# The channel mix's squared ReLU wholly on ScalarE, in a macaron RWKV layer

## The chip, the cores and the metric

The kernel runs on one core of one Trainium2 chip. The metric is the device time of one execution in microseconds. Its engines work side by side, each through a list of its own in order: TensorE (PE: matrix products, with PEld for the loading of weights), VectorE (DVE), ScalarE (ACT), GpSimd (POOL) and SyncE (SP, which here issues all transfers). They wait for each other through semaphores.

## What is computed

One layer on 2048 tokens of 256 features, float32, in three stages with residuals:

```python
x = x + 0.5 * ffn(layernorm(x))          # stage A: gated MLP, width 688
x = x + rwkv(layernorm(x))               # stage B (time mix) and M (channel mix)
x = x + 0.5 * ffn(layernorm(x))          # stage C: the same MLP again

ffn(x):  silu(x @ lut[gate_idx].T) * (x @ lut[up_idx].T) @ lut[down_idx].T   # weights drawn from 16 values
rwkv(x): xn = ln1(x); xx = shift(xn)     # one token back
         k, v, r = three mixes of xn and xx, times Wk, Wv, Wr
         x = x + (sigmoid(r) * wkv(k, v)) @ Wo.T      # wkv: a recurrence over the tokens
         xn2 = ln2(x); ck, cr = two mixes of xn2 and its shift
         h = square(relu(ck @ Wck.T))                 # width 1024: the step in question
         return x + sigmoid(cr @ Wcr.T) * (h @ Wcv.T)
```

## The kernel before

The tokens go through in eight chunks of 256 (`NC` = 8, `CT` = 256). Features lie on the partitions for the products with weights, tokens for the normalisations; TensorE transposes between the two. Large products are made of three float32r products: each operand is split into a rounded part (`_hi`, by a cast on ScalarE) and the residue (`_lo`, by a subtraction on VectorE or GpSimd), and hi by hi, hi by lo and lo by hi are added. The 256-wide weights `w_sq` (`Wk`, `Wv`, `Wr`, `Wo`, `Wcr`) are used in plain float32.

**The start.** The MLP's weights come as indices into a table of 16 values. For each of nine slices (`ORDER`), VectorE takes single bits of the indices (`bit`, `take_mask`), ScalarE and GpSimd make eight leaves from the lowest bit (`leaves_of`), and VectorE chooses among them in three levels (`choose`). ScalarE then casts the slice (`weight_hi`) and VectorE takes the residue (`weight_lo`). Beside this, TensorE runs stage A for the first four chunks (`EARLY`) slice by slice: `early_gate_up(k, q)` for half q of them, `early_down(k, c)` per chunk.

**The rest** is a software pipeline. Stage A of the four later chunks runs two chunks ahead of the time mix (`AHEAD`), the channel mix M one behind, stage C two behind. In chunk-iteration `it` the names are b = it (time mix), c = it - 1 (channel mix), f = it - 2 (stage C), d = it - 3 (output). On every engine the order of the pieces is written out by hand; iterations 3 to 6 use that engine's `steady(it)`, everything else stands as a list of calls.

**The channel mix.** `ck(c, g, it)` (TensorE, g = 0 to 3) writes 256 of the 1024 hidden features of 256 tokens, a 128x512 tile, to a bank of PSUM. `relu(c, g, it)` (ScalarE, line 886) takes ReLU from the bank to `sil`. `relu_square(c, g, it)` (VectorE, line 1253) multiplies `sil` by the bank into `hval`, which is the square of the ReLU. `hidden_hi` (ScalarE, line 733) casts `hval` to `hid_hi`, `hidden_lo` (GpSimd, line 1761) takes the residue, and `cv(c, g)` (TensorE) multiplies both by `Wcv`. Four banks `gu` are shared by M, C and A tiles (`BANKS`), two buffers of `sil` and `hval` also (`SLOTS`). `wait_slot(engine, slots, tile, it, done)` finds the tile that last used a place and waits until `done` says that it is free: `product_of` (VectorE's product is made), `lo_of` (GpSimd has taken the residue).

**Other pieces that the text names.** `time_mix(b, j)`, `att_out(b)` and `cr(c)` are TensorE's products with `w_sq`; `transposes(k, c)` write `bankT`. `wkv_state`, `wkv_scans`, `wkv_new`, `wkv_old`, `wkv_sum`, `wkv_sigmoid`, `wkv_reciprocal`, `wkv_ratio` are VectorE's recurrence; its ratio (line 1314) is what `att_out` multiplies. `wkv_exps(b, j)` (lines 838 to 849), `sigmoid_exp` (854), `tanh`, `silu` (878), `normalise` (810), `affine` (824), `z_hi` and `cmk_hi` (casts) are ScalarE's; so are `decay()` and the single small Exp activations on `warm`, which have the table of Exp loaded. `rsqrt` and `rsqrt_double` (statistics, to line 1748), `normed` (1785), `both`, `denominator` and `down_lo` are GpSimd's. `tail_lo` is a small cast for `w_tail` that the late down product of stage A waits for.

## Time and profile before

| | us |
|---|---|
| median of 3 runs | 429.55 (429.3 to 429.56) |
| the profiled execution | 429.1 |
| its span, first to last instruction | 427.3 |
| TensorE / VectorE / ScalarE / GpSimd busy | 381.7 / 323.3 / 290.0 / 200.6 |
| mean granted TensorE clock | 0.976 |

The span is what the trace covers; 1.8 us lie around it. Busy times overlap between engines. A timeline names each piece by its start, its length, its engine and line, its operation, the tile it writes and those it reads; in brackets stands how long the engine was idle before it, and on whom it waited. Pieces of the same kind that follow each other are merged, with their count.

### The profile page before, as it was taken

The page shows a single profiled execution, that of the slowest core. Times are in us where ns is not written, and L with a number is a line of the kernel's source. Part 1 is how long each engine was busy: PE and PEld are TensorE (multiplying, and loading weights), DVE is VectorE, ACT ScalarE, POOL GpSimd, SP SyncE. Part 2 cuts the span into 40 slices and gives each one's busy share as a digit, 9 for nine tenths or more (in the row PEclk, how much of TensorE's full clock was granted, in tenths as well). Part 3 has the DMA queues.
Part 4 walks back from the last instruction along what each step waited for, and adds up shares of the span by engine and source line. Part 5 has one row for each costly group of instructions (what it writes and reads, how often), then busy time and mean ns, then how long its engine had stood idle before and what let it go on. Part 6 is the DMA issues. An engine that isn't in the chain of part 4 may idle for free. (4 is left out here: it accounts for less than half of the span.)

```text
span 427.3 us, 7557 instructions
## 1 busy us (share of the span) xinstructions
PE 381.7 (89%) x2644; PEld 352.4 (82%) x2644; DVE 323.3 (76%) x586; ACT 290.0 (68%) x518; POOL 200.6 (47%) x284
## 2 busy tenths in 40 slices
PE   0259899997993999999999999999999999999986
PEld 0237688687982789999999999999999999999975
DVE  4889997643848679688889979979979988754322
ACT  5999977554799286488397487577677668455423
POOL 5400000166583545646357566575574654745513
PEclk9997999999997699999999999999999999999999
DMA  7900003020000000000000000000000000000000
GB/s 212 302 6 1 2 0 118 7 74 2 2 0 0 2 1 2 2 0 2 0 27 2 2 26 2 1 17 11 1 2 25 2 2 26 2 2 25 2 26 25
DMA packets 10245, 10.21 MB, mean 24 GB/s; under 512 B 1456, under 2 KB 8800, under 8 KB 10208
## 3 DMA queue, kind: packets, MB, share of 16 engines
q1 hardware_dynamic: 10208, 9.74, 7.3%
q8 instruction: 21, 0.34, 0.3%
q14 instruction: 16, 0.13, 0.1%
HBM read 7.64 MB, written 2.10 MB: 23 GB/s over the span
## 5 line engine op out<-in xcount | busy, mean ns | idle before, releaser
L1761 POOL TENSOR_TENSOR hid_lo<-hval,hid_hi 128x512 fp32r<-128x512 f32 x56 | 75.5, 1360 | 47.9 <-ACT hid_hi L733 47.9
L396 PE MATMUL gu<-z_hi,w_gu_hi 128*128 128x256 f32 (+1 forms) x264 | 68.3, 290 | 2.8 <-ACT z_hi L733 2.4
L396 PE MATMUL gu<-z_hi,w_gu_lo 128*128 128x256 f32 (+1 forms) x264 | 65.2, 279 | 0.0
L733 ACT CAST hid_hi<-hval 128x512 fp32r<-128x512 f32 x68 | 41.9, 617 | 29.1 <-DVE hval L1253 15.8
L396 PEld LDWEIGHTS gu<-z_hi,w_gu_hi 128*128 128x128 f32 (+1 forms) x264 | 49.3, 187 | 4.0 <-issue 2.8
L743 ACT ACTIVATE leaf<-bits,lutb,lutd 128x512 f32<-128x512 int32 (+1 forms) x69 | 48.2, 771 | 3.9 <-DVE bits L1154 3.2
L396 PEld LDWEIGHTS gu<-z_hi,w_gu_lo 128*128 128x128 f32 (+1 forms) x264 | 49.3, 187 | 0.3
L1724 POOL TENSOR_TENSOR veps<-mv,eps 128x2 f32<-128x2 f32 x20 | 4.0, 199 | 94.6 <-DVE mv L1229 87.6
L396 PE MATMUL gu<-z_lo,w_gu_hi 128*128 128x256 f32 (+1 forms) x264 | 44.3, 278 | 0.0
L1243 DVE TENSOR_TENSOR hval<-sil,gu 128x512 f32<-128x512 f32 x24 | 16.2, 674 | 26.9 <-ACT sil L878 24.6
L396 PEld LDWEIGHTS gu<-z_lo,w_gu_hi 128*128 128x128 f32 (+1 forms) x264 | 36.4, 187 | 0.1
L878 ACT ACTIVATE sil<-gu 128x512 f32<-128x512 f32 x24 | 14.4, 598 | 28.3 <-PE gu L396 28.2
L1792 POOL TENSOR_TENSOR kv_m<-ex,state 128x512 f32<-128x512 f32 x8 | 9.9, 1242 | 49.7 <-DVE state L1283 49.7
L396 PE MATMUL gu<-cmk_hi,w_ck_hi 128*128 128x256 f32 x128 | 33.0, 291 | 0.0
L396 PE MATMUL gu<-w_down_hi,hid_hi 128*128 128x256 f32 x120 | 31.2, 290 | 1.6 <-ACT w_tail L733 1.6
L396 PE MATMUL gu<-cmk_hi,w_ck_lo 128*128 128x256 f32 x128 | 31.5, 279 | 0.0
L396 PE MATMUL bankC<-w_cv_hi,hid_hi 128*128 128x256 f32 x128 | 31.0, 279 | 0.0
L396 PE MATMUL bankC<-w_cv_lo,hid_hi 128*128 128x256 f32 x128 | 30.8, 277 | 0.0
L396 PE MATMUL gu<-w_down_lo,hid_hi 128*128 128x256 f32 x120 | 30.2, 282 | 0.0
L1310 DVE RECIPROCAL kv_m<-n 128x256 f32<-128x256 f32 x16 | 27.2, 1729 | 0.2
L1253 DVE TENSOR_TENSOR hval<-sil,gu 128x512 f32<-128x512 f32 x32 | 21.1, 673 | 5.9 <-ACT sil L886 5.9
L396 PEld LDWEIGHTS gu<-w_down_hi,hid_hi 128*128 128x128 f32 x120 | 22.9, 191 | 2.1 <-DVE hval L1246 2.1
(199 smaller groups left out, 1137.9 us busy)
## 6 DMA issues: line engine op xcount, KB each, us to landing
out<-xs SPq DMA_DIRECT2D x8, 256.0 KB, 2.1
w_sq<-in_square SPq DMA_DIRECT2D x5, 256.0 KB, 3.5
xs<-in_x SPq DMA_DIRECT2D x2, 512.0 KB, 4.9
xs<-in_x SPq DMA_DIRECT2D x4, 256.0 KB, 5.5
raw_ck<-in_wck SPq DMA_DIRECT2D x2, 512.0 KB, 4.3
raw_cv<-in_wcv SPq DMA_DIRECT2D x4, 256.0 KB, 3.5
idx_gu<-in_gate SPq DMA_DIRECT2D x5, 128.0 KB, 3.8
idx_gu<-in_up SPq DMA_DIRECT2D x5, 128.0 KB, 4.4
```

The source lines that it names most:

```text
L396: mm = pe.matmul(o, l, m, start=first, stop=last, skip_group_check=True)
L733: return act.copy(dst, src)
L743: ins = act.activation(leaves[n % 2][:, j, 0:cols(n)], bit0[n % 2][:, 0:cols(n)], ACT.Identity, bias=lutb[:, 2 * j:2 * j + 1], scale=lutd[ ...
L878: act.activation(sil[:, SLOTS[i]], flat(gate), ACT.Silu).then_inc(a_sil[s], 1)
L1243: dve.tensor_tensor(h, g, flat(up), ALU.mult).then_inc(v_h[s], 1)
L1253: dve.tensor_tensor(hval[:, q], sil[:, q], flat(ck_bank(g)), ALU.mult).then_inc(v_h2, 1)
L1310: dve.reciprocal(kv_m[:, f], n2[:, f]).then_inc(v_rc, 1)
L1724: pool.tensor_tensor(veps[:, k], mv[:, k, :, 1], eps[:, 0:TT], ALU.add).then_inc(g_ve[k], 1)
L1761: pool.tensor_tensor(hid[1][:, hid_pair(tile)], whole, hid[0][:, hid_pair(tile)].bitcast(F32), ALU.subtract).then_inc(lo_of(stage, p, 1)[0 ...
L1792: pool.tensor_tensor(kv_m[:], ex[:, 2], state[:, 2, :, 0:CT], ALU.mult).then_inc(g_d1, 1)
```

## The change

VectorE's `relu_square` goes. ScalarE's `relu` becomes a `relu_square` that takes ReLU from PSUM to `sil` and then the Square of `sil` to `hval`, with a wait for its own first half between them; it also takes over the wait `lo_of` for the buffer `hval`. TensorE's waits for a bank that an M tile used last now ask for the ReLU (`read_of`, semaphore `a_rl`) and not for the square. The order of pieces is written anew on TensorE, ScalarE, VectorE and GpSimd, in the start, in `steady` and around it. What is computed stays the same. The diff, cut to what the text speaks of:

```diff
         def product_of(stage, p, count):
-            return {"A": v_h[0], "C": v_h[1], "M": v_h2}[stage], upto(HP if stage == "M" else IP, p, count)
+            return {"A": v_h[0], "C": v_h[1], "M": a_h2}[stage], upto(HP if stage == "M" else IP, p, count)
+
+        def read_of(stage, p, count):
+            return product_of(stage, p, count) if stage != "M" else (a_rl, upto(HP, p, count))
...
@@ TensorE, in gate_up, and alike in down and ck
-                wait_slot(pe, BANKS, tile, it, product_of)
+                wait_slot(pe, BANKS, tile, it, read_of)
...
@@ TensorE
             def steady(it):
                 transposes(2, c, z12_tok, (a_xn2, c + 1))
+                time_mix(b, 1)
                 down(1, d, it)
-                time_mix(b, 1)
...
                 ck(c, 2, it)
+                cr(c)
                 ck(c, 3, it)
-                cr(c)
...
                 att_out(b)
+                cv(c, 2)
                 gate_up(("C", 2), f, it)
-                cv(c, 2)
                 cv(c, 3)
...
             early_transposes(0)
+            early_transposes(1)
             early_gate_up(0, 0)
-            early_transposes(1)
...
             transposes(2, 0, z12_tok, (a_xn2, 1))
+            time_mix(1, 2)
             down(0, 2, 1)
-            time_mix(1, 2)
-            cr(0)
+            ck(0, 0, 1)
             transposes(1, 2, z12_tok, (a_xn1, 3))
-            ck(0, 0, 1)
             ck(0, 1, 1)
             transposes(0, 3, z03_tok, (v_zl[0], 4))
             ck(0, 2, 1)
+            cr(0)
             ck(0, 3, 1)
...
@@ ScalarE
-            def relu(c, g, it):
+            def relu_square(c, g, it):
+                q = SLOTS[TILES.index(("M", g))]
                 act.wait_ge(p_ck, upto(HP, g, c + 1))
                 wait_slot(act, SLOTS, ("M", g), it, product_of)
-                act.activation(sil[:, SLOTS[TILES.index(("M", g))]], flat(ck_bank(g)), ACT.Relu).then_inc(a_rl, 1)
+                wait_slot(act, SLOTS, ("M", g), it, lo_of)
+                act.activation(sil[:, q], flat(ck_bank(g)), ACT.Relu).then_inc(a_rl, 1)
+                act.wait_ge(a_rl, upto(HP, g, c + 1))
+                act.activation(hval[:, q], sil[:, q], ACT.Square).then_inc(a_h2, 1)
...
@@ ScalarE
             def steady(it):
                 carry_state(b)
+                affine(2, c, xn2, v_cy2, a_cy2, a_xn2, "ln2_w", "ln2_b", [(v_cm, upto(2, 1, c))])
                 act.activation(warm[:], mhalf[:, 0:TT], ACT.Exp)
-                affine(2, c, xn2, v_cy2, a_cy2, a_xn2, "ln2_w", "ln2_b", [(v_cm, upto(2, 1, c))])
...
                 wkv_exps(b, 1)
-                relu(c, 0, it)
-                relu(c, 1, it)
+                relu_square(c, 0, it)
                 z_hi(3, f, IP * min(a, LATE))
                 sigmoid_exp(b)
+                relu_square(c, 1, it)
                 hidden_hi(("M", 0), c, [(p_dn[0], min(a, LATE)), (p_cv, c)])
-                relu(c, 2, it)
                 hidden_hi(("M", 1), c, [(p_dn[0], min(a, LATE)), (p_cv, c)])
-                relu(c, 3, it)
+                relu_square(c, 2, it)
+                tanh(c)
                 hidden_hi(("M", 2), c, [(p_dn[0], min(a, LATE)), (p_cv, c)])
-                tanh(c)
+                relu_square(c, 3, it)
+                normalise(1, b + 1, z12_tok, xs[:, b + 1], [(p_t[2], b)])
+                hidden_hi(("M", 3), c, [(p_dn[0], min(a, LATE)), (p_cv, c)])
+                affine(1, b + 1, xn1, v_cy1, a_cy1, a_xn1, "ln1_w", "ln1_b", [(v_xm, upto(3, 2, b + 1))])
                 silu(("C", 0), f, it)
-                hidden_hi(("M", 3), c, [(p_dn[0], min(a, LATE)), (p_cv, c)])
-                normalise(1, b + 1, z12_tok, xs[:, b + 1], [(p_t[2], b)])
-                affine(1, b + 1, xn1, v_cy1, a_cy1, a_xn1, "ln1_w", "ln1_b", [(v_xm, upto(3, 2, b + 1))])
...
@@ ScalarE, the start
             early_silu(1, 0)
+            normalise(0, 0, z03_tok, xs[:, EARLY + 0], [(p_t[0], 0)])
...
             leaves_of(6, (1, 0))
+            decay()
+            weight_hi(5)
             leaves_of(7, (7, 6))
-            early_silu(2, 1)
-            weight_hi(5)
             leaves_of(7, (5, 4))
+            down_hi(0)
             early_silu(3, 0)
...
             early_silu(4, 1)
+            act.activation(warm[:], mhalf[:, 0:TT], ACT.Exp)
+            early_silu(5, 0)
             weight_hi(8)
...
             silu(("A", 2), 0, -2)
+            tail_lo()
+            normalise(1, 0, z12_tok, xs[:, 0], [(p_t[2], -1)])
+            hidden_hi(("A", 2), 0, [(p1_dn, EARLY * KI), (p_dn[0], 0)])
             z_hi(0, 1, 0)
-            tail_lo()
-            hidden_hi(("A", 2), 0, [(p1_dn, EARLY * KI), (p_dn[0], 0)])
...
+            z_hi(0, 2, 0)
             hidden_hi(("A", 2), 1, [(p1_dn, EARLY * KI), (p_dn[0], 1)])
             split_late_raws()
-            z_hi(0, 2, 0)
             wkv_exps(0, 0)
...
@@ VectorE
-            def relu_square(c, g, it):
-                q = SLOTS[TILES.index(("M", g))]
-                dve.wait_ge(a_rl, upto(HP, g, c + 1))
-                wait_slot(dve, SLOTS, ("M", g), it, lo_of)
-                dve.tensor_tensor(hval[:, q], sil[:, q], flat(ck_bank(g)), ALU.mult).then_inc(v_h2, 1)
...
@@ VectorE
             def steady(it):
                 channel_dx(c)
-                last(d)
                 cmix_whole(c, 0)
                 cmix_whole(c, 1)
+                wkv_scans(b, 0)
                 cmk_lo(c)
-                wkv_scans(b, 0)
                 wkv_scans(b, 1)
+                last(d)
                 stats_x1(b + 1)
-                relu_square(c, 0, it)
-                relu_square(c, 1, it)
-                z_low(3, f)
                 wkv_new(b)
                 wkv_old(b)
-                relu_square(c, 2, it)
                 wkv_sum(b)
-                relu_square(c, 3, it)
+                z_low(3, f)
                 wkv_sigmoid(b)
                 wkv_reciprocal(b, 0)
                 wkv_reciprocal(b, 1)
-                product(("C", 0), f, it)
                 time_dx(b + 1)
                 wkv_ratio(b)
                 tmix_whole(b + 1, 0)
+                product(("C", 0), f, it)
...
@@ VectorE, the start
+            bit(0)
             take_mask(0, 0)
             take_mask(0, 2)
-            bit(0)
...
@@ GpSimd
             def steady(it):
+                both(c)
                 rsqrt(3, f)
-                both(c)
-                normed(b)
                 denominator(b)
                 hidden_lo(("M", 0), c)
                 hidden_lo(("M", 1), c)
+                normed(b)
                 rsqrt_double(b + 1)
...
@@ GpSimd, the first late chunk
             down_lo(1)
-            normed(0)
             hidden_lo(("A", 0), 0)
             down_lo(2)
             hidden_lo(("A", 1), 0)
+            normed(0)
+            hidden_lo(("A", 2), 0)
```

## Rows read from the trace of the kernel before

**Rows 1.** The page's first part: busy time, share of the span, instructions.
```profile
PE 381.7 (89%) x2644; PEld 352.4 (82%) x2644; DVE 323.3 (76%) x586; ACT 290.0 (68%) x518; POOL 200.6 (47%) x284
```
**Rows 2.** Busy time by stretch; after POOL the clock, DMA share, GB/s.
```profile
130.00:140.00 10.00, 2.68 (x15) 2.21 (x14) 9.43 (x14) 8.61 (x16) 2.50 (x2) 0.67 0.00 0
140.00:150.00 10.00, 9.12 (x35) 7.19 (x33) 5.59 (x15) 2.11 (x5) 6.62 (x13) 0.65 0.01 2
...
280.00:313.00 33.00, 32.94 (x249) 31.60 (x249) 29.67 (x54) 23.36 (x45) 19.59 (x28) 1.00 0.03 9
```
**Rows 3.** Timelines of a steady chunk, four engines: start, length, piece, idle before.
```profile
246.71 1.89 PE L402 MATMUL bankA<-mix,w_sq 128*128 128x256 f32 x8
...
264.62 0.67 DVE L1253 TENSOR_TENSOR hval<-sil,gu 128x512 f32<-128x512 f32 x1
...
268.56 0.20 POOL L1748 TENSOR_TENSOR shift<-scale,nmean 128x4 f32<-128x4 f32 x1
...
268.80 1.09 ACT L810 ACTIVATE z_tok<-xs,shift,scale 128x256 f32<-128x256 f32 x2
...
269.95 0.66 PE L475 MATMUL bankT<-ident,z_tok 128*128 128x128 f32 x4
...
277.11 0.28 PE L396 MATMUL bankC<-w_cv_hi,hid_hi 128*128 128x256 f32 x1
...
279.83 1.89 PE L402 MATMUL bankA<-mix,w_sq 128*128 128x256 f32 x8
```
**Rows 4.** Timelines of ScalarE, VectorE and TensorE ahead of the first output product.
```profile
118.60 0.57 ACT L733 CAST z_hi<-bankT 128x512 fp32r<-128x512 f32 x1
...
132.90 0.60 ACT L854 ACTIVATE er<-bankC 128x512 f32<-128x512 f32 x1
...
137.79 0.69 DVE L1314 TENSOR_TENSOR ng<-ng,kv_m 128x512 f32<-128x512 f32 x1
...
138.54 3.78 PE L402 MATMUL bankA<-w_sq,ng 128*128 128x256 f32 x8 [7.32 <-DVE ng L1314]
```
**Rows 5.** VectorE's groups: count, busy us, mean ns, idle before and its releaser.
```profile
L1253 DVE TENSOR_TENSOR hval<-sil,gu 128x512 f32<-128x512 f32 x32 | 21.1, 673 | 5.9 <-ACT sil L886 5.9
```
**Rows 6.** The same view of ScalarE.
```profile
L733 ACT CAST hid_hi<-hval 128x512 fp32r<-128x512 f32 x68 | 41.9, 617 | 29.1 <-DVE hval L1253 15.8 <-DVE hval L1243 8.7 <-DVE hval L1246 4.4
L886 ACT ACTIVATE sil<-gu 128x512 f32<-128x512 f32 x32 | 18.9, 593 | 7.0 <-PE gu L396 7.0
...
L878 ACT ACT_TABLE_LOAD x10 | 12.8, 1283 | 0.2
```
**Rows 7.** Timelines of GpSimd and TensorE around the first late down product.
```profile
93.77 1.11 POOL L1785 TENSOR_SCALAR y<-xs,scale,shift 128x256 f32<-128x256 f32 x2
...
98.19 0.36 PE L396 MATMUL gu<-w_down_hi,hid_hi 128*128 128x256 f32 x1 [1.59 <-ACT w_tail L733]
...
102.25 0.50 PE L396 MATMUL gu<-w_down_hi,hid_lo 128*128 128x256 f32 x2 [0.49 <-POOL tail_a L1758]
```
**Rows 8.** Timeline of ScalarE in the start.
```profile
62.06 0.62 ACT L733 CAST w_gu_hi<-leaf 128x512 fp32r<-128x512 f32 x1 [0.66 <-DVE leaf L1168]
...
80.51 1.28 ACT L791 ACT_TABLE_LOAD   x1
81.81 0.20 ACT L791 ACTIVATE wdec<-par 128x2 f32<-128x2 f32 x1
```
**Rows 9.** Timeline of TensorE in the start.
```profile
65.40 1.28 PE L449 MATMUL gu<-z0q_hi,w_gu_hi 128*128 128x512 f32 x4
...
76.93 0.68 PE L449 MATMUL gu<-z0q_hi,w_gu_hi 128*112 128x512 f32 x2 [0.78 <-ACT w_dr L733]
...
86.75 0.66 PE L475 MATMUL bankT<-ident,z_tok 128*128 128x128 f32 x4
```
**Rows 10.** Timelines of TensorE and VectorE after the first output product.
```profile
155.79 1.97 PE L402 MATMUL bankC<-w_sq,cmix 128*128 128x256 f32 x8 [0.78 <-ACT er L854]
...
169.39 0.99 DVE L1314 TENSOR_TENSOR ng<-ng,kv_m 128x512 f32<-128x512 f32 x1
```

384 lines of the change are left out of this document (181 added, 203 removed).

## The prediction

> **What bounds the kernel now.** The page's busy line comes first: TensorE is busy 381.7 of 427.3 us, VectorE 76%, ScalarE 68% [rows 1]. An average over stages says little, so the busy times by stretch come next. From 280 to 313 us TensorE works 32.94 of 33 us at a granted clock of 1.00, VectorE 29.67, ScalarE 23.36; between 130 and 140 us TensorE has only 2.68 us of work, and its granted clock in the 20 us from 130 on is 0.67 and 0.65, that is, for most of it the lower of the two levels of 1.2 and 2.4 GHz [rows 2]. Then the timeline of TensorE: a steady chunk lasts 279.83 - 246.71 = 33.12 us, from one chunk's first time-mix product to the next [rows 3], and the written-out steady order runs four times. Its largest wait after the start is 7.32 us, until 138.54, for VectorE's ratio of the first chunk [rows 4]. So TensorE bounds the steady chunks and the tail; the other engines bound the start and the passage around 131 to 147 us. Work that leaves VectorE gains nothing by itself in the steady chunks: there the change pays only where a wait of TensorE shrinks, and costs only where one appears.
>
> **Part 1, the squares.** 32 products of 128x512 leave VectorE, 673 ns each, 21.1 us [rows 5]. 32 Squares go to ScalarE. The trace has no Square; the nearest rows are the ReLU out of PSUM, 593 ns, and a cast of the same tile from SBUF to SBUF, 617 [rows 6]. I take 0.62, since the Square also reads and writes SBUF, and bound it by 0.59 and 0.68 (0.06 us for the new wait between ReLU and Square, the time from the ratio's end at 138.48 to the product it releases [rows 4]). That makes 20 us, or 2.5 a chunk: ScalarE goes from 23.4 to 25.9 us of a steady chunk and VectorE from 29.7 to 27.0, both under 33.1 [rows 2, 3]. Beside TensorE this costs **0**. Its cover is TensorE's own 33 us; if ScalarE's order made TensorE late, each microsecond would count four times.
>
> **Part 2, the waits that move.** TensorE reuses a bank after the ReLU instead of the square. It has no idle time in the steady stretch to win back [rows 2]: **0**. ScalarE takes over the wait for GpSimd's residue of the tile two places earlier; queued behind it are tanh, the casts of tiles 2 and 3 and the next chunk's normalisation. Tile 2's square ran at 264.62 and the product that reads it at 277.11 [rows 3], so 12 us of TensorE work cover the cast and the residue between; the normalisation is part 3's.
>
> **Part 3, the steady order.** GpSimd now does two `normed` pieces (1.11 us, [rows 7]) ahead of the statistics for the next chunk's time mix. Before, these end at 268.56 + 0.20, ScalarE's normalisation starts at 268.80 and takes 1.09, and the transposes that need it start at 269.95, 0.06 us later [rows 3]: no slack. In its favour, the scans come earlier in VectorE's new order, so GpSimd's denominator and the two residues before the statistics start 0.4 us earlier, and VectorE's reciprocals are over by then. Walking both orders with the durations of the trace I get statistics 0.1 to 0.2 us later: 4 x 0.12 = **+0.5 us**. Bounds 0 and 4 x 0.7 = +2.8 (nothing of the 1.11 us regained but the 0.4).
>
> **Part 4, the start.** ScalarE's cast of the weight slice for the fifth early product ran at 62.06 [rows 8], the product itself at 65.40 [rows 9]. New ahead of this cast are the decay's Exp with its table load (1.28 + 0.20), another load to go back to SiLU (1.28) [rows 6, 8], one late normalisation (1.09, as in [rows 3]) and a cast of down weights (0.5): 4.4 us. Later leaf choices cost 1.4 more by my walk; the first bit's place at the head of VectorE's queue gives 0.6 us back. The cast ends near 67.9 instead of 62.68. TensorE, which by then has done one early down block (0.86 us) more, starts that product at 67.95 instead of 65.40: +2.55 - 0.86. The wait of 0.78 us at 76.93 [rows 9] is filled, and about 0.1 is lost at the last blocks: **+1.0 us** at the transposes that closed the start at 86.75 [rows 9]. The second new Exp load, for the warm-up between two SiLUs, falls where ScalarE waits for TensorE: 0, and 1.28 twice if that cover is gone. Bounds of the part: 0 and +2.7 us. The second early transposes now stand ahead of the first gate product, so TensorE idles there for some 8 us; the slices after it wait for ScalarE in any case.
>
> The price of a load here: 1283 ns each, ten alike [rows 6], and the activation behind one starts at 81.81, 0.02 us after its end [rows 8]. The Trainium skill (ScalarE: Activation LUTs, section "What ACT_TABLE_LOAD costs") adds a drain and says 2.66 us for each switch; by that page the two switches before the cast would cost 2.8 us more, an estimate, and the start +3.8. The rows show no such gap behind a load, and the sum keeps 1.28.
>
> **Part 5, 88 to 131 us.** TensorE's first late down product waits 1.59 us for `w_tail`, and 0.49 for a residue further on [rows 7]. ScalarE's small cast for `w_tail` now stands ahead of a normalisation and of z's cast, and GpSimd's `normed` no longer delays the cast's input; next late is the SiLU in front of it. The waits fall to 0.8 and 0.1: **-1.2 us**, bounds 0 and -2.1.
>
> **Part 6, the wait until 138.54.** From z's cast at 118.60 to the sigmoid's exponential at 132.90 ScalarE works without a gap, then VectorE up to the ratio at 137.79 [rows 4]. The new order takes only z's cast (0.48 to the next piece) out of this chain and delays its head by 0.1: **-0.4 us**. TensorE's stall stays above 6 us, so I expect the low clock after it to stay [rows 2].
>
> **Part 7, 138 to 213 us.** `cr` moves behind three channel products, and its wait of 0.78 us for the sigmoid goes; without squares in its way the second chunk's ratio, which ran at 169.39, is 2 us earlier [rows 10], and with it go 0.7 us of small waits for squares and for that ratio. Against this, the warm-up's table load no longer precedes the second chunk's exponentials, so 1.28 us [rows 6] fall into their chain; the channel cast and the bank of the transposes behind it then make TensorE wait about 1.0 us by my walk. -0.78 - 0.7 + 1.0: **-0.5 us**, bounds -1.3 and +0.5.
>
> **Part 8, the tail.** Its order stays; one bank waits some 0.1 us for a residual that VectorE now does later: **+0.1**.
>
> **Sum:** 0 + 0 + 0.5 + 1.0 - 1.2 - 0.4 - 0.5 + 0.1 = -0.5 us. The profiled execution took 429.1 us (span 427.3 and 1.8 around it), so 428.6 by its own time. It lay 0.45 under the median of 429.55, against which the forecast is **429.0 us**.
>
> **Rivals.**
> - *Faster, the start is covered* (20%): ScalarE's 4.4 us find more cover than I gave, part 4 costs 0, part 3 costs 0 and part 7 reaches its better end: 429.0 - 1.0 - 0.5 - 0.8 = 426.7. For: half of the moved pieces stand ahead of waits. Against: the cast at 62.06 had only 0.66 us of idle time before it [rows 8].
> - *Slower, GpSimd's chain in the steady chunks* (12%): part 3 at its worse end, 429.0 - 0.5 + 2.8 = 431.3. It decides as soon as the statistics end over 0.1 us later in the chunk than 268.76 - 246.71 = 22.05 us [rows 3]. For: the row has no slack. Against: the earlier scans.
> - *Slower, the loads at the start* (16%): all of ScalarE's added work lies on the path, +2.7 instead of +1.0: 430.7, and 431.8 with another 1.1 us from the long first idle stretch of TensorE. The page's drain cited in part 4 would end near the same time.
> - *Square is in none of the loaded tables* (2%): each switch to it is a load [rows 6]; four more a chunk are 5.1 us of ScalarE, and the normalisation of part 3 comes 3.5 us late in four chunks: 429.0 + 14 = 443. The Trainium skill (same page, section "Table sets: the hidden batching unit") names ReLU, copy and identity as members of every set, and not Square; no row here shows one.
>
> **How the numbers follow.** The forecast has 50%. Its terms are good to some 0.5 us each, 1.2 together, and this kernel's measurement tells about 0.2%, 0.86 us, from no change: 16% of the chance lies below that, 27% within, 7% above. Faster: 16 + 20 = 36%. Within: 27 + 3 (mild ends of the slower cases) = 30%. Slower: 34%. The range 426.7 to 431.8 reaches from the first rival to the far end of the third.
>
> **What would show it.** Right: the fifth early product's slice cast near 67.9 us; the closing transposes of the start near 87.8; the wait for `w_tail` near 0.8; a wait over 6 us for the first ratio, with a clock near 0.65 behind it; steady chunks of 33.1 to 33.3 us; ScalarE near 312 us and VectorE near 302. Wrong: chunks over 33.5 us (part 3), a start that ends before 86.8 or after 89.5 (part 4), a first-ratio wait under 5 us (part 6), or table loads at the Squares.

## The result, and the profile after

The changed kernel takes 431.4 us (median of 6 executions, 430.94 to 434.09); the kernel before, run beside it, 429.43. The ratio is 1.0064, 95% interval 1.0036 to 1.0091: slower by 0.6%, where 429.0 was forecast with a range of 426.7 to 431.8. The first trace of the changed kernel is of its longest execution, 434.09 us with a span of 432.1. A second trace (the run after_again, 431.84 us, span 429.8) lies near the median, and the rows below are of that one unless said otherwise. Line numbers have moved: ReLU is L892, Square L894, the casts L737, the ratio L1316, the normalisation L814, `normed` L1767. Execution times of both kernels fall into groups by the mean granted clock that stands beside each execution; where that matters, the clock is named.

The page's busy line, and the busy times by stretch that answer to [rows 1, 2] (PE, PEld, DVE, ACT, POOL, then clock, DMA share, GB/s):

```profile
PE 378.4 (88%) x2644; PEld 349.8 (81%) x2644; DVE 309.4 (72%) x554; ACT 313.8 (73%) x554; POOL 199.0 (46%) x284
```
```profile
130.00:140.00 10.00, 3.42 (x21) 3.04 (x22) 8.73 (x12) 7.77 (x16) 3.99 (x4) 0.77 0.00 0
140.00:150.00 10.00, 9.12 (x42) 7.36 (x41) 7.10 (x19) 4.29 (x9) 6.23 (x14) 0.89 0.01 2
280.00:313.00 33.00, 32.73 (x248) 31.36 (x247) 27.18 (x50) 25.45 (x48) 18.63 (x28) 1.00 0.03 9
```

The squares are where the diff puts them: ScalarE's busy time is 23.8 us larger, VectorE's 13.9 smaller. In the steady stretch TensorE is still the bound, but is busy for 0.2 us less of the 33 than before. Behind the first ratio the clock is low for a shorter time: it is 0.77 and 0.89 in the 20 us from 130 on, where it was 0.67 and 0.65.

ScalarE's groups that answer to [rows 6]: count, busy us, mean ns, idle before and its releaser.

```profile
L894 ACT ACTIVATE hval<-sil 128x512 f32<-128x512 f32 x32 | 20.2, 632 | 1.0
L892 ACT ACTIVATE sil<-gu 128x512 f32<-128x512 f32 x32 | 19.0, 594 | 7.8 <-POOL hid_lo L1743 4.9 <-PE gu L400 2.7
...
L882 ACT ACT_TABLE_LOAD x10 | 12.8, 1283 | 0.2
```

A Square takes 632 ns (0.62 forecast), and no table load stands at L894: the fourth rival fell. The Trainium skill (ScalarE: Activation LUTs, section "Table sets: the hidden batching unit") does not name Square among the functions that every set has; here the tables that were loaded for Exp, tanh and SiLU served it, in 32 calls without a load of its own. The ReLU now waits 4.9 us in all for GpSimd's residue: that is the wait `lo_of` which ScalarE took over.

TensorE's rows that answer to [rows 3, 4, 7, 8, 9, 10]; the last bracket is the idle time before the piece and what ended it:

```profile
68.34 0.97 PE L453 MATMUL gu<-z0q_hi,w_gu_hi 128*128 128x512 f32 x3 [0.96 <-ACT w_gu_hi L737]
...
88.21 0.66 PE L479 MATMUL bankT<-ident,z_tok 128*128 128x128 f32 x4
...
99.26 0.37 PE L400 MATMUL gu<-w_down_hi,hid_hi 128*128 128x256 f32 x1 [1.20 <-DVE hval L1254]
...
138.96 1.65 PE L406 MATMUL bankA<-w_sq,ng 128*128 128x256 f32 x3 [6.41 <-DVE ng L1316]
...
188.80 0.50 PE L400 MATMUL gu<-w_down_hi,hid_lo 128*128 128x256 f32 x2 [0.59 <-POOL tail_a L1740]
...
195.09 0.39 PE L400 MATMUL gu<-cmk_hi,w_ck_hi 128*128 128x256 f32 x1 [1.07 <-DVE xs L1226]
...
270.82 0.66 PE L479 MATMUL bankT<-ident,z_tok 128*128 128x128 f32 x4 [0.18 <-ACT z_tok L814]
...
348.22 0.66 PE L479 MATMUL bankT<-ident,z_tok 128*128 128x128 f32 x4 [0.81 <-ACT z_tok L814]
```

Three of these waits did not exist before: 0.59 us for the residue `tail_a` and 1.07 for the late residual, both ahead of the third output product, and 0.81 for `z_tok` behind the last steady chunk. A fourth, the small wait for `z_tok`, now comes in every steady chunk (0.40, 0.18, 0.27 and 0.17 us); before, only the first of them had one, of 0.23.

To compare kernels stretch by stretch I take the starts of `att_out` in TensorE's timeline. The first, second, third and seventh stand behind the same work in both orders; between the third and the seventh lie four steady chunks. "To the end" is to the start of TensorE's last row.

| kernel | median us | ratio to before | 1st product at | 1st to 2nd | 2nd to 3rd | 3rd to 7th | 7th to the end |
|---|---|---|---|---|---|---|---|
| before | 429.55 | | 138.54 | 32.08 | 37.50 | 131.42 | 83.85 |
| changed, first trace | 431.4 | 1.0064 | 138.71 | 32.12 | 39.71 | 132.11 | 85.57 |
| after_again | 431.45 | 1.0069 | 138.96 | 29.97 | 39.66 | 131.98 | 85.34 |
| old_order | 453.03 | 1.0568 | 140.33 | 32.81 | 38.01 | 151.77 | 85.32 |
| old_order_4buf | 432.38 | 1.0080 | 139.44 | 33.24 | 37.71 | 131.94 | 83.91 |
| old_mid | 431.95 | 1.0077 | 137.91 | 34.89 | 38.04 | 131.42 | 85.34 |
| exp_late | 431.44 | 1.0069 | 139.09 | 32.34 | 37.81 | 131.95 | 86.79 |
| normed_gap | 431.25 | 1.0057 | 139.05 | 30.16 | 39.66 | 130.36 | 85.13 |
| old_tail | 431.48 | 1.0058 | 138.36 | 29.79 | 39.72 | 132.01 | 83.73 |
| tail_line | 432.30 | 1.0079 | 138.09 | 29.90 | 39.67 | 131.97 | 85.42 |
| loads_back | 431.62 | 1.0055 | 137.11 | 31.78 | 39.74 | 131.96 | 85.35 |
| three_moves | 428.46 | 0.9992 | 138.17 | 29.84 | 37.81 | 130.36 | 83.78 |
| before_filled | 427.63 | 0.9971 | 139.69 | 29.65 | 37.49 | 131.28 | 85.41 |
| after_filled | 431.14 | 1.0056 | 139.03 | 29.46 | 39.68 | 131.95 | 85.36 |
| old_order_4buf_filled | 432.02 | 1.0074 | 138.66 | 32.59 | 37.72 | 132.02 | 85.45 |
| three_moves_filled | 427.55 | 0.9968 | 138.53 | 31.00 | 37.81 | 130.36 | 85.34 |
| before_filled3 | 426.69 | 0.9951 | 138.18 | 29.66 | 37.48 | 131.32 | 83.79 |
| three_moves_filled3 | 425.78 | 0.9930 | 138.16 | 29.47 | 37.81 | 130.32 | 83.80 |
| four_moves_filled3 | 424.81 | 0.9914 | 137.43 | 29.46 | 37.86 | 130.30 | 83.73 |
| squares_back_filled3 | 431.02 | 1.0052 | 137.25 | 33.75 | 39.56 | 130.81 | 83.91 |

The stretches of one trace do not add up to a median: "1st to 2nd" moves by 2.4 us with the clock, and the last one by 1.6 (both below). Three differences stand in every trace in which the new order is as it was: +2.2 from the second to the third product, +0.5 to +0.7 in the four steady chunks, and +1.3 to +1.7 behind them (+2.9 in exp_late, whose clock is 0.50 from 415 to 418 us).

### The profile page after: what moved, and what is told of

Same layout as the page of the kernel before. It is cut to its first block and busy times, and to the rows that moved or that the text cites. A ratio compares the mean times of both kernels' runs of the same rounds, so it can differ in the third digit from the quotient of the medians.

```text
span 432.1 us, 7528 instructions
## 1 busy us (share of the span) xinstructions
PE 381.6 (88%) x2644; PEld 352.0 (81%) x2644; DVE 309.7 (72%) x554; ACT 313.9 (73%) x554; POOL 198.3 (46%) x284
## 5 line engine op out<-in xcount | busy, mean ns | idle before, releaser
L400 PE MATMUL gu<-z_hi,w_gu_hi 128*128 128x256 f32 (+1 forms) x264 | 67.2, 287 | 3.7 <-ACT z_hi L737 1.4
L737 ACT CAST hid_hi<-hval 128x512 fp32r<-128x512 f32 x68 | 41.1, 613 | 19.3 <-DVE hval L1251 11.8
L400 PE MATMUL gu<-cmk_hi,w_ck_hi 128*128 128x256 f32 x128 | 33.9, 298 | 1.4 <-DVE xs L1226 1.1
L1251 DVE TENSOR_TENSOR hval<-sil,gu 128x512 f32<-128x512 f32 x24 | 16.4, 683 | 22.9 <-ACT sil L882 22.9
L400 PE MATMUL bankC<-w_cv_hi,hid_hi 128*128 128x256 f32 x128 | 31.9, 285 | 0.0
L1720 POOL TENSOR_TENSOR veps<-mv,eps 128x2 f32<-128x2 f32 x8 | 1.6, 195 | 55.1 <-DVE mv L1237 54.3
L882 ACT ACTIVATE sil<-gu 128x512 f32<-128x512 f32 x24 | 13.8, 595 | 17.2 <-PE gu L400 17.1
L400 PEld LDWEIGHTS gu<-cmk_hi,w_ck_hi 128*128 128x128 f32 x128 | 24.1, 188 | 2.1 <-DVE xs L1226 1.3
L892 ACT ACTIVATE sil<-gu 128x512 f32<-128x512 f32 x32 | 19.0, 595 | 7.9 <-POOL hid_lo L1743 4.9
```

Of the source, the lines that this page charges most:

```text
L400: mm = pe.matmul(o, l, m, start=first, stop=last, skip_group_check=True)
L737: return act.copy(dst, src)
L882: act.activation(sil[:, SLOTS[i]], flat(gate), ACT.Silu).then_inc(a_sil[s], 1)
L892: act.activation(sil[:, q], flat(ck_bank(g)), ACT.Relu).then_inc(a_rl, 1)
L1251: dve.tensor_tensor(h, g, flat(up), ALU.mult).then_inc(v_h[s], 1)
L1720: pool.tensor_tensor(veps2[:, 0], var, eps[:, 0:TT], ALU.add).then_inc(g_ve[1], 1)
```

## The experiments

**A second look at the changed kernel** (after_again, no edit).

> The changed kernel as it is, for a second trace of it. Its first trace spans 432.1 us and lies 2.7 us above the median of 431.4, so its losses against the kernel before (+0.2 us up to the second output product, +2.1 between 170 and 213 us, +0.9 in the steady chunks, +1.7 in the last chunks) add up to twice what the medians differ by. If the losses are those of the order, they stand in this trace too, and the 2.5 us too much sit in one stretch of low granted clock, with a span of some 429.6. If they are not, the stretches change from trace to trace and no single one of them carries the difference.

Measured: the losses between the second and third product, in the steady chunks and in the tail are the same in both traces to 0.25 us. The first trace is 2.15 us longer from the first product to the second, where its clock is low for longer, so most of the excess sits in one stretch.

**The Square alone, in the order of before** (old_order). On ScalarE, in every place where `relu` stood; of VectorE's calls, which go, one is shown:

```diff
-                act.activation(sil[:, SLOTS[TILES.index(("M", g))]], flat(ck_bank(g)), ACT.Relu).then_inc(a_rl, 1)
+                wait_slot(act, SLOTS, ("M", g), it, lo_of)
+                act.activation(sil[:, q], flat(ck_bank(g)), ACT.Relu).then_inc(a_rl, 1)
+                act.wait_ge(a_rl, upto(HP, g, c + 1))
+                act.activation(hval[:, q], sil[:, q], ACT.Square).then_inc(a_h2, 1)
...
-                relu_square(c, 0, it)
```

> The Square alone: the kernel before with its order of pieces on every engine, only that ScalarE squares right behind each ReLU, VectorE's 32 squares are gone and the banks are freed by the ReLU. Theory 1 (the order costs, the moved Square is free): 429.4 us, +-0.7. Theory 2 (the Square on ScalarE costs by itself, 20 us more on an engine that feeds TensorE): 431.4 or more, with waits of TensorE for casts of hval in every steady chunk.

Measured: 453.03 us, ratio 1.0568 (1.0538 to 1.0598), 24 us over before, some 20 of it in the four steady chunks. There TensorE waits 12.9 us in all for tanh, and its products are busy for 7.9 us longer than before (138.85 against 130.99): the granted clock falls behind these waits (0.76 from 240 to 247 us, 0.60 from 278 to 282). The first theory, as it stood, fell; the second named the wrong place, as the next rows show. ScalarE's and TensorE's waits of old_order (sum, times, longest), then the timelines of GpSimd, ScalarE and TensorE in one steady chunk:

```profile
ACT sil L892 <- POOL hid_lo L1743: 17.7, 12, 2.2
...
PE bankC L400 <- ACT th L869: 12.9, 4, 3.3
```
```profile
268.14 1.20 POOL L1774 TENSOR_TENSOR kv_m<-ex,state 128x512 f32<-128x512 f32 x1 [6.72 <-DVE state L1285]
...
270.68 1.83 POOL L1743 TENSOR_TENSOR hid_lo<-hval,hid_hi 128x512 fp32r<-128x512 f32 x1
...
272.62 0.60 ACT L892 ACTIVATE sil<-gu 128x512 f32<-128x512 f32 x1 [2.19 <-POOL hid_lo L1743]
...
274.47 1.28 POOL L1743 TENSOR_TENSOR hid_lo<-hval,hid_hi 128x512 fp32r<-128x512 f32 x1 [1.97 <-ACT hid_hi L737]
...
275.87 0.60 ACT L892 ACTIVATE sil<-gu 128x512 f32<-128x512 f32 x1 [1.48 <-POOL hid_lo L1743]
...
277.54 0.59 ACT L869 ACTIVATE th<-bankC 128x512 f32<-128x512 f32 x1
...
278.19 0.58 PE L400 MATMUL bankC<-w_cv_hi,hid_hi 128*128 128x256 f32 x1 [3.20 <-ACT th L869]
```

GpSimd begins the residue of tile 0 at 270.68, behind the denominator, which waits for VectorE's scans. The third ReLU needs that residue's buffer and stands on ScalarE until 272.62; the fourth stands until 275.87 for the next residue; tanh, queued behind both, ends at 278.13, and TensorE has waited 3.20 us for it. SiLU and the next normalisation are queued behind tanh. Before, the same wait stood on VectorE, where it cost nothing: the third square came late enough behind VectorE's other pieces, all of its idle time ahead of squares was for the ReLU [rows 5], and ScalarE's queue ran past it. In the changed kernel (after_again) the casts of tiles 0 and 1 both stand ahead of the third ReLU, so GpSimd takes the two residues in one go, and tanh stands ahead of the fourth ReLU; only the third waits, for 0.97 us:

```profile
263.21 3.02 POOL L1743 TENSOR_TENSOR hid_lo<-hval,hid_hi 128x512 fp32r<-128x512 f32 x2 [1.40 <-ACT hid_hi L737]
...
264.63 0.60 ACT L892 ACTIVATE sil<-gu 128x512 f32<-128x512 f32 x1 [0.97 <-POOL hid_lo L1743]
```

**The same with more buffers** (old_order_4buf). Two places of `bits`, unused behind the start, become the third and fourth buffer of `hval`:

```diff
+        hv = [hval[:, 0], hval[:, 1], bits[:, 0].bitcast(F32), bits[:, 1].bitcast(F32)]
+        HSLOTS = [0, 1, 2, 3, 0, 1, 2, 0, 1, 2]
...
-                wait_slot(act, SLOTS, ("M", g), it, lo_of)
+                wait_slot(act, HSLOTS, ("M", g), it, lo_of)
```

> The Square on ScalarE in the order of before, as in old_order, with four buffers of hval in place of two, so that the wait for GpSimd's residue, which ScalarE took over, falls due two tiles later. Theory A (that wait holds ScalarE's queue up, and with it tanh, SiLU and the normalisation behind it): the waits of the third and fourth ReLU for the residue (17.7 us in all) go, 453.0 falls to 430 or 431. Rival B (20 us more on ScalarE are too much for this order): it stays over 440, and the time between ReLUs is work.

Measured: 432.38 us, 1.4 over the upper end of theory A's forecast; the four steady chunks take 131.94 instead of 151.77. Theory A holds in what it says of the cause: 20.7 of the 24 us were the moved wait and not ScalarE's 20 us of work. The other 3.5 are taken up again with the waits filled. Of ScalarE's group of ReLUs only this is left as idle time:

```profile
L894 ACT ACTIVATE sil<-gu 128x512 f32<-128x512 f32 x32 | 18.9, 591 | 3.1 <-PE gu L402 3.1
```

**The order, stretch by stretch** (old_mid, old_tail). The changed kernel, with the lists of all four engines between the first output product and `steady(3)`, or behind `steady(6)`, taken from the kernel before (squares on ScalarE).

> The changed kernel with the order of before between the first output product and the first steady chunk (about 138 to 247 us) on all four engines; Square on ScalarE. Theory 1, the order in this stretch costs 2.1 to 2.6 us (extra loads of Exp's table, the fourth late residual behind the product with the exponentials): 431.4 - 2.3 = 429.1, +-0.6. Theory 2, the Square costs: 431.4, +-0.4.

> The changed kernel with the order of before behind the last steady chunk only, on all four engines. Theory 1, the order there costs (transposes ahead of the last time-mix product 0.8 us, a later ratio 0.4): 431.4 - 1.2 = 430.2, +-0.4. Theory 2, the Square costs: 431.4, +-0.4.

old_mid was 431.95, so the forecast of 429.1 missed. The table says why: the second stretch gave 1.6 of its 2.2 us back (38.04), but from the first to the second product the old order, with squares on ScalarE, takes 34.89; TensorE waits there 2.2 us for casts of `hval`, which it did in neither kernel. Swapping a whole stretch undid a gain together with a loss. (Its third to seventh product takes what it took before, 131.42: the first of the four steady chunks, which follows on the old lists, got 0.5 us shorter than in after_again.) old_tail gave back the tail's loss whole (83.73); its median did not move, and the 430.2 of its first theory missed, since 8 of its 11 executions had a mean clock of 0.988 or less, where 11 of the 14 of the changed kernel had 0.991 or 0.992. At 0.992 it took 429.4 (three executions) against 431.3 of the changed kernel at 0.991 and 0.992.

**One line each** (exp_late, normed_gap, tail_line, loads_back), all in the changed kernel:

```diff
# exp_late, ScalarE
             normalise(2, 1, z12_tok, x2, [(p_t[1], min(3, NC))])
-            act.activation(warm[:], mhalf[:, 0:TT], ACT.Exp)
...
+            act.activation(warm[:], mhalf[:, 0:TT], ACT.Exp)
             wkv_exps(2, 0)
# normed_gap, GpSimd's steady
                 denominator(b)
+                normed(b)
                 hidden_lo(("M", 0), c)
                 hidden_lo(("M", 1), c)
-                normed(b)
# tail_line, TensorE
+            time_mix(7, 0)
             transposes(2, 6, z12_tok, (a_xn2, 7))
-            time_mix(7, 0)
# loads_back, ScalarE (VectorE's constants() goes behind tmix_whole(0, 0))
-            decay()
...
-            act.activation(warm[:], mhalf[:, 0:TT], ACT.Exp)
...
+            decay()
+            act.activation(warm[:], mhalf[:, 0:TT], ACT.Exp)
             z_hi(0, 0, 0)
```

> The changed kernel, with one line of ScalarE moved: the small Exp that loads Exp's table ahead of the third chunk's exponentials stands right in front of them and no longer between two SiLUs. Theory 1 (the two loads among the SiLUs and the one that then has to be made in the chain of the exponentials are what TensorE waits for at 188.8 and 195.1 us, 0.59 and 1.07 us): from the second to the third output product 38.3 +-0.3 us in place of 39.7, the whole 430.1. Rival (the waits come from VectorE's late state and residual, not from the loads): only the 0.59 go, 430.8, and the wait for the residual stays near 1.1.

exp_late's second to third product takes 37.81: 1.9 of the 2.2 us are back, more than expected; the wait for the residual is gone and that for `tail_a` is 0.21. ScalarE's rows in after_again, then in exp_late:

```profile
175.34 1.28 ACT L1064 ACT_TABLE_LOAD   x1
...
179.03 1.28 ACT L882 ACT_TABLE_LOAD   x1
...
188.07 1.28 ACT L845 ACT_TABLE_LOAD   x1
189.36 1.06 ACT L845 ACTIVATE ex<-ex 128x1024 f32<-128x1024 f32 x1
```
```profile
187.43 1.28 ACT L1073 ACT_TABLE_LOAD   x1
...
190.00 1.06 ACT L845 ACTIVATE ex<-ex 128x1024 f32<-128x1024 f32 x1
```

Three loads became one. In the new order the warm-up Exp stood between two SiLUs, so that SiLU's table was loaded again at 179.03 and Exp's once more at 188.07, in the chain of the exponentials. The kernel before has one load in that place too (at 186.34), so the two ahead of it are what is new. The Trainium skill (ScalarE: Activation LUTs, section "What ACT_TABLE_LOAD costs") adds a drain to each load; the load at 188.07 starts 0.02 us after the piece ahead of it ends, and the exponential behind it 0.01 us after the load's end, so the trace does not agree, and 1.28 us was the right price. What was wrong is where I counted it.

> The changed kernel, with GpSimd's two normed pieces in the steady chunks ahead of the first residue of the channel mix, where it has a gap of 1.40 us, and not between the second residue and the statistics. Theory 1 (part 3 of the prediction: these pieces make the statistics late): TensorE's waits for the transposed normalisation in the four chunks (0.40, 0.18, 0.27, 0.17) vanish, 431.4 - 1.0 = 430.4 +-0.3. Rival (ScalarE, with its squares, is what makes the normalisation late): the statistics come 1.1 us earlier, the waits stay, 431.4 +-0.2.

The four steady chunks take 130.36, 1.6 less than after_again and 1.1 less than before, and TensorE has no wait left between 214 and 339 us. GpSimd's and ScalarE's rows of one chunk in after_again, and in normed_gap:

```profile
266.23 1.09 POOL L1767 TENSOR_SCALAR y<-xs,scale,shift 128x256 f32<-128x256 f32 x2
...
269.43 0.20 POOL L1730 TENSOR_TENSOR shift<-scale,nmean 128x4 f32<-128x4 f32 x1
...
269.67 1.09 ACT L814 ACTIVATE z_tok<-xs,shift,scale 128x256 f32<-128x256 f32 x2 [1.62 <-POOL shift L1730]
```
```profile
261.59 1.96 POOL L1767 TENSOR_SCALAR y<-xs,scale,shift 128x256 f32<-128x256 f32 x2
...
268.43 0.20 POOL L1730 TENSOR_TENSOR shift<-scale,nmean 128x4 f32<-128x4 f32 x1
...
268.67 1.10 ACT L814 ACTIVATE z_tok<-xs,shift,scale 128x256 f32<-128x256 f32 x2 [0.32 <-POOL shift L1730]
```

ScalarE waited 1.62 us for the statistics, 0.32 are left. Part 3's mechanism holds. That the gain is larger than the waits (1.0 us) was not expected. The other 0.6 us are busy time: TensorE's products of these four chunks are busy for 130.32 us, in after_again for 130.92, at a clock of 1.00 in both. Why they take less is not shown.

> The changed kernel with one line of TensorE moved: the transposes for the seventh chunk's channel mix stand behind the last chunk's first time-mix product again, not ahead of it. Theory 1 (this line alone makes the loss behind the last steady chunk: the transposes wait 0.81 us for the normalisation, which the product would cover): from the seventh to the last output product and on to the last down product 83.9 +-0.2 us in place of 85.3, about all that old_tail gave back (83.7); whole 430.0 to 430.6. Rival (other moves there carry it): 84.5 or more.

tail_line gave nothing back (85.42). The wait at the transposes went, and another came, 12 us later:

```profile
360.50 0.36 PE L400 MATMUL gu<-cmk_hi,w_ck_hi 128*128 128x256 f32 x1 [1.08 <-DVE xs L1370]
```

The third channel product of the seventh chunk needs VectorE's residual `last(4)`. In the old order `cr(6)` stands ahead of that product and covers it; in the new one `cr(6)` comes behind all four. In the changed kernel the transposes' wait had made that product late enough. So the rival holds: the tail's loss is not one line, and taking one wait away brought the next one up; old_tail mends the stretch as a whole.

> The changed kernel with the decay's Exp and the warm-up Exp of the start back behind the last early SiLU (and VectorE's three small constants behind the first time-mix mix, as before). Theory 1 (part 4 of the prediction: two loads of Exp's table and a load back to SiLU's, 3.8 us, stand ahead of the cast for the fifth early product): the cast at 67.7 us comes 2.5 us or more earlier, the transposes that close the start at 87.0 +-0.4 in place of 88.2. Rival (VectorE's choices or the late normalisation set that cast): it moves by under 1 us and the close stays at 88.

The cast comes at 65.76 instead of 67.68, 1.9 us earlier where 2.5 or more were expected, and the transposes that close the start at 86.34 instead of 88.21, more than expected. Theory 1 holds for the close; the cast lies between the two theories. In three traces with this edit the first output product is at 137.11, 137.43 and 137.25, in the eleven other traces with the new start between 137.91 and 139.09.

```profile
65.76 0.60 ACT L737 CAST w_gu_hi<-leaf 128x512 fp32r<-128x512 f32 x1
```
```profile
86.34 0.66 PE L479 MATMUL bankT<-ident,z_tok 128*128 128x128 f32 x4
```

None of the four medians fell by more than 0.2 us (431.25 to 432.30, against 431.45), though 430.1, 430.4 and 430.0 to 430.6 were forecast for the first three. In many executions the clock was low for longer than in after_again: the mean is 0.988 or less in 9 of 11, 9 of 12, 3 of 6 and 7 of 12, and in 3 of 14 of the changed kernel. At 0.990 or more exp_late took 429.8 (two executions), normed_gap 429.6 to 430.3 (three), loads_back 429.8 (the median of five) and tail_line 431.2 (three), against 431.3 of the changed kernel.

**Three moves together** (three_moves: exp_late, normed_gap and old_tail).

> The changed kernel with exp_late's line moved, normed_gap's piece moved, and the order of before behind the last steady chunk (old_tail). Theory 1 (three separate places of the new order cost 1.3, 1.0 and 1.9 us at the same granted clock, the Square nothing): 431.4 - 4.2 = 427.2 +-0.6, under both kernels. Theory 2 (they hide one another, or the clock takes it back): 429 or more.

Measured: 428.46, ratio 0.9992 (0.9968 to 1.0016), between the two theories. The stretches add up as expected (37.81, 130.36, 83.78); the executions at a mean clock of 0.992 took 425.7, those at 0.979 430.1. So the clock had to be taken out of the comparison.

**Idle products in TensorE's waits** (before_filled, after_filled, old_order_4buf_filled, three_moves_filled). Ahead of `att_out(0)` come 48 products of `w_gu`'s rounded part, 128x256, which nobody reads:

```diff
+            pe.wait_ge(a_xn1, 2)
+            keep_warm(48, bankT)
             att_out(0)
```

> The kernel before, with 48 idle products (rounded weights by themselves, 128x256, into the bank of the transposes, which nobody reads) in TensorE's wait for the first ratio. Theory 1: the low granted clock after that wait (0.50 from 133.35 to 147.01 us in its trace) comes of the idle stretch; with work in it the clock stays at 1.00, and the 8.5 us from 138.54 to 147.01 take half: 428.9 - 4.2 = 424.7. Rival: the clock falls all the same, or what it costs is hidden by VectorE's chain: 428.9 +-0.5.

> The changed kernel with the same 48 idle products in the same wait. With the clock out of the comparison, the kernels differ by their schedules alone. Theory 1 (the schedule costs 3.5 to 4 us, and a shorter stretch at the lower clock, 6.4 us against 13.7 in the traces, hid some 2 of them): 431.4 - 1.7 = 429.7, that is 4 to 5 us over before_filled. Rival (the schedule costs the 2.2 us that the medians show): 2.2 over before_filled.

> The Square on ScalarE in the order of before, with four buffers of hval, and the same idle products: the move of the Square alone, without the moved wait and without the clock. Theory 1 (the Square is nearly free): 1 to 2 us over before_filled, most of it in the second output product's chain, none in the steady chunks. Rival (ScalarE's 20 us lie on the path): 4 or more over before_filled.

> three_moves with the same idle products. Theory 1: its three places cost 1.9 + 1.0 + 1.9 us at one clock, so 429.7 - 4.8 = 424.9, level with before_filled and 4 under the kernel before as it is. Rival: 426.5 or more, as the medians of three_moves and of the changed kernel differ by 3.0.

Busy times by stretch, from 134 us, of before, after_again and before_filled (the third number from the right is the granted clock):

```profile
134.00:142.00 8.00, 3.46 (x8) 2.52 (x8) 7.56 (x13) 5.07 (x10) 1.27 (x1) 0.50 0.00 0
142.00:150.00 8.00, 7.12 (x30) 5.86 (x29) 3.95 (x9) 1.79 (x4) 6.62 (x13) 0.69 0.01 2
```
```profile
134.00:142.00 8.00, 3.04 (x7) 2.51 (x8) 7.88 (x13) 4.61 (x11) 2.50 (x2) 0.59 0.00 0
142.00:150.00 8.00, 7.12 (x37) 5.72 (x37) 5.11 (x14) 3.59 (x8) 6.23 (x14) 0.98 0.01 2
```
```profile
134.00:142.00 8.00, 6.79 (x48) 6.03 (x47) 7.85 (x14) 6.18 (x12) 1.31 (x1) 1.00 0.01 2
142.00:150.00 8.00, 6.35 (x39) 5.69 (x40) 5.45 (x12) 3.07 (x6) 6.34 (x10) 1.00 0.00 0
```

The clock fell because TensorE was idle: with work in the wait it stays at 1.00, the higher of the two levels. From the first to the second product before_filled takes 29.65 us where before took 32.08, as much as after_filled (29.46). In the medians the kernel before gains 1.4 us by it (429.04 beside it to 427.63; 4.2 were expected, but with the faster clock TensorE's next wait, for the second residual, grew from 0.9 to 2.0 us), the changed one only 0.3 (to 431.14). With the clock out of it the schedules differ by 3.5 us: more than the 2.0 and 2.45 by which the medians had differed, and less than the 4 to 5 of the first theory. three_moves_filled is at 427.55, level with before_filled; 424.9 was forecast, so its rival holds for the median. In its trace the clock falls behind two later waits (0.57 from 143 to 147 and from 409 to 413 us), and its one execution at a mean clock of 1.00 took 425.22.

old_order_4buf_filled is 432.02, 4.4 over before_filled, so the first theory's 1 to 2 us missed, and the median is where the rival had it. Part of it is clock: in its trace the clock falls to 0.57 between 143 and 147 us in spite of the products, at a wait of 1.98 us for the second residual. At a mean clock of 0.992 it took 429.7 (three executions), 2.4 over before_filled's 427.3. The steady chunks are at 132.02: moving the Square costs 0.7 us there, and most of the rest lies from the first to the second product (32.59 against 29.65, the clock's part in it). Not free, but small against the wait.

**All waits filled** (before_filled3, three_moves_filled3): 14 more idle products ahead of `time_mix(1, 0)`, and 8 and 6 on either side of `transposes(3, 7)`.

> The kernel before with idle products in three waits of TensorE: 48 in the one for the first ratio, as in before_filled, 14 in the one behind it for the second residual (2.0 us in before_filled), 8 and 6 in the last two waits for the normalisation (1.0 and 0.8 us). Theory: the stretches at the lower clock that stand behind these waits in the traces (3.4 us around 411 us in before_filled) go: 426.6 +-0.5, against 427.6 with one wait filled. Rival: they cost nothing, 427.6.

> three_moves with the same three waits filled. Theory: 425.2 to 425.8, as in the one execution of three_moves_filled at a clock of 1.00 (425.22), 0.8% under the kernel before and 1 us under before_filled3. Rival: 427.5, as with one wait filled.

Measured: 426.69 and 425.78, both as expected to 0.3. The last stretch of before_filled3 is 83.79 against 85.41 in before_filled: that 1.6 us was the clock, which had fallen around 411 us behind the last normalisation's wait.

**The best order, and the Square's place in it** (four_moves_filled3: three_moves_filled3 with loads_back's lines; squares_back_filled3: the same with ReLU alone on ScalarE, VectorE's product and the bank freed by the product).

> three_moves_filled3 with loads_back's lines too (decay's Exp, the warm-up Exp and VectorE's constants back behind the start). Theory 1: the start's loss stands ahead of everything and, at one clock, comes through whole: in the trace of loads_back the first output product was at 137.11 in place of 138.96 us, so 425.8 - 1.8 = 424.0 +-0.4, 1.2% under the kernel before. Rival (the wait for the first ratio swallows it): 425.8 +-0.3.

> four_moves_filled3 with the squares back on VectorE: ScalarE takes the ReLU alone, VectorE multiplies it by the bank, the bank is free after that. The rest of the order is the new one, the squares put where VectorE's order leaves room. Theory 1 (TensorE sets the steady chunks, and where the Square is taken is worth nothing there; in the two written-out iterations VectorE's 8 squares, 5.4 us, lie in the chains of the second and third ratio): 0 to 1.5 us over four_moves_filled3. Rival (the place of the Square is what the new order lives on): 3 us or more over it, with TensorE's waits for squares in every chunk.

four_moves_filled3 takes 424.81 us, ratio 0.9914 (0.9885 to 0.9944): faster than both kernels, and 1.9 under before_filled3, which has the same waits filled. Of the start's 1.8 us, 1.0 arrive, so neither theory's time is met. squares_back_filled3 takes 431.02, 6.2 more. Its steady chunks differ by 0.5 and its tail by 0.2; from the first to the third product it loses 6.0, some of it to the clock, which was down between 160 and 164 us. Neither theory fits: the steady part is as theory 1 says, the size as the rival says. Its largest new waits of TensorE:

```profile
PE bankC L406 <- ACT er L864: 2.1, 1, 2.1
...
PE bankT L479 <- DVE z_lo L1158: 1.0, 1, 1.0
```

How much of the 6.0 comes of the places that I gave the eight squares there is open.

## Why the prediction was wrong, by its own steps

Its direction was wrong: -0.5 us forecast, +2.0 measured. Steps 7 and 8 failed, and the clock, which entered the sum only through part 6, moved by itself. That 431.4 still lies in the range is luck: the range's upper end stood for the loads at the start and for GpSimd's chain, and these cost little more than the sum had for them.

- **Part 1 (0):** right in its duration (0.62, measured 632 ns), and nearly right in its effect: no wait of TensorE for a Square in the steady chunks. In the order of before, with four buffers and the wait filled, the four steady chunks take 0.7 us more.
- **Part 2 (0):** right for the new order, but the cover that I named, 12 us of TensorE work behind the third square, is not enough by itself: in the old order the same wait costs some 20 us. By the rows, what carries it is ScalarE's new order, with both casts ahead of the third ReLU and tanh ahead of the fourth; no run moves these lines alone, so that is read and not shown. I priced the wait and listed what is queued behind it, and did not ask what the sum would be without the reordering, although the part ought to say what it costs if the cover is gone.
- **Part 3 (+0.5):** right in size and cause: +0.6 from the third to the seventh product, and normed_gap, which takes `normed` away from ahead of the statistics, takes TensorE's waits away.
- **Part 4 (+1.0):** nearly right. The cast ended at 68.1 and 68.3 (67.9 forecast), the close came at 88.0 and 88.2 (87.8), 1.3 and 1.5 later than before, and taking the loads back brought the close to 86.34.
- **Part 5 (-1.2):** nearly right, by another wait: the first late down product waits 1.20 us instead of 1.59, and for VectorE's product, not for the SiLU ahead of `w_tail`; the wait of 0.49 went. In the first trace the offset fell from +1.3 at the close to +0.25 at the next gate product.
- **Part 6 (-0.4):** not there: from the gate product at 104 us to the first output product the offset went from +0.25 to +0.17 in the first trace and from +0.37 to +0.42 in the second, so that this product stands at 138.71 and 138.96, not ahead of 138.54. The wait stayed above 6 us, as said (6.41).
- **Part 7 (-0.5):** the step that failed. From the first to the second product the schedule gained 0.2 at full clock, not far from the 0.5. But from the second to the third it lost 2.2, outside my bounds of -1.3 and +0.5. I had walked the second chunk's exponentials, and put a table load of 1.28 us there; the third chunk's, where the moved warm-up costs two loads more and the late residual stands behind them, I did not walk.
- **Part 8 (+0.1):** failed by its premise, "its order stays". I named the mechanism, a bank that waits for a residual which VectorE does later, but two more lines of TensorE's tail had moved (the transposes ahead of the last time mix, `cr` behind the channel products). Measured +1.3 to +1.7; old_tail gave all of it back (83.73 us against 83.85 before).
- **The clock:** "I expect the low clock after it to stay" was right, and its size was not in the sum. In most executions it stays low for a shorter time than before (the windows above), which gave some 1.1 us back: filling the wait gains 1.4 us in before, 0.3 in the changed kernel. What decides how long it stays low is not shown. (The mean clocks of the two kernels cannot be set side by side: from 31 to 38 us the clock of before is 0.52, that of the changed kernel 1.00.)

With the clock held, the terms measured are +0.6 (part 3), -0.2 and +2.2 (part 7), +1.6 (part 8) and about 0 up to the first product: +4.2 by the traces, 3.5 by the medians. The other 0.7 is not accounted for; the place of the first product alone differs by 1.2 us among traces of the same start. The clock takes 1.1 of it back. In this order the Square itself is not what cost: three_moves_filled3, with all squares on ScalarE, is 0.9 us under before_filled3. Of the rivals, the load's price at the start was the right mechanism in the wrong place: loads did cost the kernel its gain, at the third chunk's exponentials.

## What to carry to other kernels

A step that moves to another engine takes its waits along, and in an in-order queue a wait costs what is queued behind it: ask for the sum with the move alone, then with the order that makes room for it. Where an order is rewritten, walk every written-out stretch, not the one with the largest wait, and look at each table load for what runs on either side of it. And where TensorE's clock falls behind a wait, compare schedules with the wait filled: here the medians showed 2.0 us of a difference of 3.5.

## What was not expected of the hardware

VectorE lost 21.1 us of squares, but its busy time fell by only 13.9. Two groups had become longer without any change in their work. The rows of before, then of after_again:

```profile
L1306 DVE SCALAR_TENSOR_TENSOR n<-er,kv_m 128x512 f32<-128x512 f32 x8 | 5.5, 682 | 0.1
...
L1283 DVE TENSOR_TENSOR_SCAN state<-ex,state,kv_m 128x256 f32<-128x256 f32 x16 | 11.9, 744 | 0.3
```
```profile
L1308 DVE SCALAR_TENSOR_TENSOR n<-er,kv_m 128x512 f32<-128x512 f32 x8 | 10.0, 1247 | 0.3 <-ACT er L858 0.2
...
L1285 DVE TENSOR_TENSOR_SCAN state<-ex,state,kv_m 128x256 f32<-128x256 f32 x16 | 14.7, 918 | 0.3
```

4.5 and 2.8 us, which is the 7 us that my forecast of VectorE's busy time (302) missed. Both groups read two operands from SBUF. The scans' 2.8 us are one scan of 3.52 us at 123.49, beside residues of `Wcv` that GpSimd takes in a row; the others take 0.72 to 0.75 there. Of the eight pieces of L1308, two run with no work of GpSimd beside them and take 0.69 us; the other six start while GpSimd takes a residue of the channel mix, and take 1.21 to 1.79:

```profile
162.13 1.58 POOL L1743 TENSOR_TENSOR hid_lo<-hval,hid_hi 128x512 fp32r<-128x512 f32 x1 [0.93 <-ACT hid_hi L737]
...
162.47 1.79 DVE L1308 SCALAR_TENSOR_TENSOR n<-er,kv_m 128x512 f32<-128x512 f32 x1
```

Each of these seven long pieces ends 0.55 us after the residue beside it (here 164.26 and 163.71). The Trainium skill (SBUF — State Buffer, section "SBUF: two separate sides") says that VectorE with two SBUF inputs and GpSimd share a pair of ports, and that the one which starts later waits for the other's whole instruction; the rows agree, and the scan went further: it waited for three residues one behind the other, the last of which ended at 126.46. No run here took GpSimd's work away to show it. TensorE bounds the steady chunks, so it cost nothing there.

Forty-eight products that nobody reads make the kernel before faster, by 0.3% (0.9971, 0.9949 to 0.9993), and 76 of them by 0.5% (0.9951, 0.9931 to 0.9972): the lower clock behind a wait of 6 to 7 us costs more than the wait's own end suggests.
